# A later place for one pair of VectorE operations in an attention kernel, and one block of heads fewer in its seven-product scheme

## What was changed

Three things are done. In VectorE's loop over the heads, the reciprocal and scale of a head's second half (`prob_scales(h + 2, 1)`) move from the end of one pass, ahead of the additions of the projection, into the next pass, behind the first sums of the forms of attention. One turn of four heads by seven products becomes two turns of two heads done directly; the turns after the last of four use the two sets of buffers by turns, and half of the turned-back blocks are added in each of two turns. With one set of w_o forms fewer, group 1 makes none; x is read three tiles at a time, ahead of the group that uses them (tiles 0 to 2 for group 1, 3 to 5 for group 2, 6 and 7 for group 3), in place of three and a fourth that waited for a buffer.

```diff
-TURNS = (2, 2, 4, 4, 4, 4, 4, 4, 2, 2)
-BY_SEVEN = range(2, 8)
+TURNS = (2, 2, 4, 4, 4, 4, 4, 2, 2, 2, 2)
+BY_SEVEN = range(2, 7)
-W_TURNS = {1: 0, 2: 1, 3: 2, 8: 3, 9: 4, 10: 5}
+W_TURNS = {2: 0, 3: 1, 8: 2, 9: 3, 10: 4}
+W_BEFORE_X = 2
...
-    if n == LAST_TURN:
-        return [(kind, n - 1, t) for t in range(B) for kind in ("tile", "back")]
-    return [("tile", n - 1, t) for t in range(B)]
+    made = n - 1 - BY_SEVEN[-1]
+    return [(kind, n - 1, t) for t in range(B) for kind in ("tile", "back")
+            if kind == "tile" or made == 1 + t // HALF]
...
             for g in range(GROUPS):
                 if g == 1:
-                    load_wo(0, 0)
-                    load_wo(0, 1)
-                if g in (1, 2):
-                    for n in range(4 * (g - 1), 4 * g - 1):
+                    for n in range(3):
                         load_x_tile(n)
...
                     for t in places:
                         store_c11(g, t)
-                    if g in (1, 2):
-                        load_x_tile(4 * g - 1)
...
+                    if g in (1, 2):
+                        for n in range(3 * g, min(3 * g + 3, B)):
+                            load_x_tile(n)
+                    if g == 1:
+                        load_wo(0, 0)
+                        load_wo(0, 1)
                     for t in places:
                         store_c12(g, t)
...
                 if g in (1, 2):
-                    for b in range(4 * (g - 1), 4 * g):
+                    for b in range(3 * (g - 1), 3 * g):
                         x_moments(b)
...
                 if g == 3:
+                    for b in range(6, B):
+                        x_moments(b)
                     dve.wait_ge(x_moments_made, B)
...
                     sum_p4(h - 1)
                 elif summed:
                     sum_p5(h - 1)
+                if 1 < h and h + 1 < H:
+                    prob_scales(h + 1, 1)
                 if ahead:
                     negate_and_max(h + 2, 0)
...
                 if ahead:
                     negate_and_max(h + 2, 1)
-                    prob_scales(h + 2, 1)
                 for item in behind:
                     add_out(item)
```

More of the change, by code:

```diff
@@ L348, in piece_place @@
                 j = i - FIRST_OF[TURN_OF[i]]
-                if TURN_OF[i] in (0, LAST_TURN):
+                if TURN_OF[i] % 2 == 0:
                     return w_ring[j][:, 0, :].bitcast(F32R), w_ring[j][:, 1, :].bitcast(F32R)
@@ L358, in attn_place @@
             j = h - FIRST_OF[TURN_OF[h]]
-            both = forms if TURN_OF[h] in (0, LAST_TURN) else attn_std
+            both = forms if TURN_OF[h] % 2 == 0 else attn_std
             return both[:, 2 * j, :], both[:, 2 * j + 1, :]
@@ L505, in load_wo @@
             def load_wo(m, r):
-                if m in (0, 3):
+                if m in (0, W_BEFORE_X):
                     for i in range(STEPS):
-                        sp.wait_ge(t_lo_made[i], (0 if i == S_P1 else 1) + m // 3)
+                        sp.wait_ge(t_lo_made[i], (0 if i == S_P1 else 1) + m // W_BEFORE_X)
                     sp.wait_ge(first_t_lo, 2)
@@ L584, in _ @@
                     store_wo(W_TURNS[g - 1], (S_P6, S_P7, S_P4, S_P3))
-                if g > 1 and g in W_TURNS:
+                if g > 2 and g in W_TURNS:
                     load_wo(W_TURNS[g], 0)
@@ L912, in copy_x @@
                 if b == 0:
-                    act.wait_ge(form_lo_made, STEPS * 3)
+                    act.wait_ge(form_lo_made, STEPS * W_BEFORE_X)
                 if b == HALF:
-                    act.wait_ge(wo_stored[0], 16 * 6)
-                    act.wait_ge(wo_stored[3], 16 * 3)
+                    act.wait_ge(wo_stored[0], 32 * W_BEFORE_X)
+                    act.wait_ge(wo_stored[3], 16 * W_BEFORE_X)
                 for c in range(C):
@@ L991, in piece_hi @@
                 act.wait_ge(piece_loaded[n % 2], 16 * (n // 2 + 1))
-                if kind == "last" or TURN_OF[h] == LAST_TURN:
+                if kind == "last":
                     act.wait_ge(out_projected, done_with(BY_SEVEN[-1]))
+                elif TURN_OF[h] == BY_SEVEN[-1] + 1:
+                    act.wait_ge(out_projected, WO_FREE)
                 elif TURN_OF[h] > 1:
-                    act.wait_ge(out_projected, WO_FREE)
+                    act.wait_ge(out_projected, done_with(TURN_OF[h] - 2))
                 elif n == 0:
@@ L1008, in attn_rounded @@
                 act.wait_ge(attn_made, 2 * h + half + 1)
-                if TURN_OF[h] == LAST_TURN:
-                    act.wait_ge(out_projected, done_with(BY_SEVEN[-1]))
+                if TURN_OF[h] == BY_SEVEN[-1] + 1:
+                    act.wait_ge(out_projected, done_with(1))
                 elif TURN_OF[h] > 1:
-                    act.wait_ge(out_projected, done_with(1))
+                    act.wait_ge(out_projected, done_with(TURN_OF[h] - 2))
                 act.activation(attn_place(h)[0][:, half * BANK:(half + 1) * BANK], attended[half][:, :],
@@ L1361, in _ @@
                     for i in (1, 2):
-                        dve.wait_ge(wo_stored[i], 16 * 6)
+                        dve.wait_ge(wo_stored[i], 32 * W_BEFORE_X)
                     for k in range(3):
@@ L1461, in first_half_rest @@
                     block_lo(h, 0, S_P1)
+            last_tile = {}
             def add_tile(n, t):
@@ L1477, in add_tile @@
                 else:
-                    dve.wait_ge(out_added, COUNT["tile", 1, t] + 1)
+                    dve.wait_ge(out_added, last_tile[t] + 1)
                     ins = dve.tensor_tensor(acc[:, t, :], bank, acc[:, t, :], ALU.add)
                 ins.then_inc(out_added, 1)
+                last_tile[t] = m
             def add_back(n, t):
@@ L1484, in add_back @@
                 dve.wait_ge(out_projected, m + 1)
-                dve.wait_ge(out_added, COUNT["tile", n, t] + 1)
+                dve.wait_ge(out_added, last_tile[t] + 1)
                 dve.tensor_tensor(acc[:, t, :], out_bank[m % 2][:, :], acc[:, t, :], ALU.add).then_inc(out_added, 1)
+                last_tile[t] = m
             last_unit = {}
@@ L1583, in make_x1 @@
                 dve.wait_ge(out_projected, len(WORK) + t + 1)
-                dve.wait_ge(out_added, COUNT["back", LAST_TURN - 1, t] + 1)
+                dve.wait_ge(out_added, last_tile[t] + 1)
                 dve.tensor_tensor(acc[:, t, :], score[t % 2][:, :], acc[:, t, :], ALU.add).then_inc(x1_made, 1)
```

## The program it belongs to

```python
# x (8,128,512), ctx (8,128,512), H = 32 heads of DH = 128
h  = layernorm(x);  hn = rmsnorm(h, ln_weight)
q, k, v = hn @ w_q.T, ctx @ w_k.T, ctx @ w_v.T          # 512 -> 4096 each
s  = einsum('bqhd,bkhd->bhqk', q, k) + position_bias
p  = where(mask, softmax(where(mask, s, -inf)), 0)
a  = einsum('bhqk,bkhd->bqhd', p, v)                    # per head 1024 x 128
x1 = x + tanh(g0) * (h + a.reshape(1024, 4096) @ w_out.T)
y  = layernorm(x1)
out = x1 + tanh(g1) * (y @ W_base.T + b_base + delta(y))  # delta: top 2 of 8 rank-16 experts
```

## Where the time went without the edit

| what | value |
|---|---|
| median of 3 runs | 888.32 us |
| profiled execution: its own time, its span | 885.28 us, 883.4 us |
| busy: PE, VectorE, ScalarE, GpSimd | 831.7, 547.2, 460.6, 448.9 us |
| granted TensorE clock, 60 to 80 us | 0.84 (PE busy 12.76 of 20.00 us) |
| granted TensorE clock, 90 to 130 us | 0.96 (PE busy 36.03 of 40.00 us) |
| granted TensorE clock, 130 to 425 us | 1.00 (PE busy 295.00 of 295.00 us) |
| PE busy, 540 to 720 us (heads in turns of four) | 163.30 of 180.00 us |
| one 128x512 matmul to the next in the chain that ended last | 0.23 us |

### One profiled run, no edit

One profiled execution on the slowest core, in us unless ns is written; L12 is line 12 of the kernel. 1 busy time (PEld: TensorE's weight loads), 2 busy tenths in 40 slices (PEclk: granted clock), 3 DMA queues, 4 the chain that ended last, 5 costly groups with the idle time before them and its releaser, 6 DMA issues.

```text
span 883.4 us, 13382 instructions
## 1 busy us (share of the span) xinstructions
PE 831.7 (94%) x4298; PEld 694.1 (79%) x4298; DVE 547.2 (62%) x1316; ACT 460.6 (52%) x1109; POOL 448.9 (51%) x325
## 2 busy tenths in 40 slices
PE   8996989999999999999999998899998999899897
PEld 7785868888888888888878887777777777777786
DVE  6885565844343494756643666676667777755674
ACT  4645444645354464545533866666665565633332
POOL 0275435452625455262413766666666666643365
PEclk9998999999999999999999999999999999999999
DMA  6464969676364636869587986676767676741011
GB/s 238 166 233 145 373 250 347 247 264 229 117 215 144 201 124 216 286 252 361 223 300 256 326 291 222 230 263 235 248 221 253 236 260 231 249 163 50 10 37 60
DMA packets 108356, 193.70 MB, mean 219 GB/s; under 512 B 8704, under 2 KB 51840, under 8 KB 108288
## 3 DMA queue, kind: packets, MB, share of 16 engines
q1 hardware_dynamic: 108288, 192.86, 62.4%
HBM read 118.38 MB, written 74.45 MB: 218 GB/s over the span
## 4 chain that ended last, share of the span: by engine, by line
PE 60%; DVE 14%; POOL 9%; ACT 7%; issue 6%; DMA 3%; SPq 0%; DVEq 0%; ACTq 0%; POOLq 0%
PE chain L1669 9%; PE chain L1670 9%; PE chain L1671 9%; PE extra L1669 7%; PE extra L1671 7%; PE extra L1670 7%; ACT probs L984 4%; POOL forms L767 4%; DVE probs L1396 3%; POOL full_bias L735 3%; DVE acc_seven L1505 2%; DMA x_ring<-in_x 2%; PE chain L1818 1%; PE extra L1897 1%; DVE w_lo L1159 1%
## 5 line engine op out<-in xcount | busy, mean ns | idle before, releaser
L707 POOL TENSOR_TENSOR w_lo<-w_raw,w_hi 128x1024 fp32r<-128x1024 f32 x33 | 82.0, 2484 | 205.7 <-ACT w_hi L849 205.5
L984 ACT ACTIVATE probs<-probs,neg_max 128x128 f32<-128x128 f32 x256 | 99.6, 390 | 71.0 <-DVE neg_max L1396 71.0
L743 POOL TENSOR_TENSOR probs<-probs,prob_scale 128x512 f32<-128x512 f32 x64 | 66.7, 1042 | 103.6 <-DVE prob_scale L1407 101.7
L1669 PE MATMUL chain<-t_hi,w_hi 128*128 128x512 f32 x256 | 100.0, 391 | 0.0
L1671 PE MATMUL chain<-t_hi,w_lo 128*128 128x512 f32 x256 | 99.6, 389 | 0.0
L1670 PE MATMUL chain<-t_lo,w_hi 128*128 128x512 f32 x256 | 99.6, 389 | 0.0
L849 ACT ACTIVATE w_hi<-w_raw 128x1024 fp32r<-128x1024 f32 x59 | 62.4, 1059 | 67.7 <-PE extra L1671 57.2
L1897 PE MATMUL extra<-forms,w_ring 128*128 128x512 f32 x168 | 74.8, 445 | 23.0 <-DVE acc_seven L1505 17.5
L735 POOL TENSOR_TENSOR full_bias<-mask_bias,pos_bias 128x1024 f32<-128x1024 f32 x32 | 76.1, 2378 | 35.9 <-DVE neg_max L1396 18.5
L1669 PE MATMUL extra<-t_hi,w_hi 128*128 128x512 f32 x192 | 75.0, 390 | 1.0 <-DVE dve_out L1217 1.0
L1671 PE MATMUL extra<-t_hi,w_lo 128*128 128x512 f32 x192 | 74.7, 389 | 0.0
(11 more groups left out here) (219 smaller groups left out, 2065.8 us busy)
## 6 DMA issues: line engine op xcount, KB each, us to landing
w_ring<-wo_scr SPq DMA_DIRECT2D x42, 512.0 KB, 5.7
kT<-k_scr SPq DMA_DIRECT2D x32, 512.0 KB, 3.7
qT<-q_scr SPq DMA_DIRECT2D x32, 512.0 KB, 4.6
v<-v_scr SPq DMA_DIRECT2D x32, 512.0 KB, 4.3
v_scr<-dve_out SPq DMA_DIRECT2D x48, 256.0 KB, 4.1
wo_scr<-t_sum SPq DMA_DIRECT2D x24, 512.0 KB, 4.9
k_scr<-dve_out SPq DMA_DIRECT2D x48, 256.0 KB, 2.2
q_scr<-dve_out SPq DMA_DIRECT2D x48, 256.0 KB, 4.0
```

Of the source, the lines that this page charges most:

```text
L707: pool.tensor_tensor(w_lo[i][:, :], w_from[i][:, :], w_hi[i][:, :].bitcast(F32), ALU.subtract).then_inc(w_lo_made[i], 1)
L984: ins = act.activation(probs[p][:, b, :], probs[p][:, b, :], ACT.Exp, bias=neg_max[:, p, b:b + 1], scale=-1.0, accum_out=sums[:, p, b:b + 1])
L1669: pe.matmul(to, lh, rh, start=start, stop=False, skip_group_check=True)
```

## On the chip

New time over old: 0.9724, so faster.

The kernel after takes 864.34 us (median of 4 runs, 862.24 to 865.01) against 888.54 us (887.26 to 889.65): a ratio of 0.9724, 95% interval 0.9703 to 0.9745, 24.2 us less. The profiled execution after took 865.01 us, its slowest; the one before took 885.28 us, less than every timed one. So the two traces show only 20.2 us (spans 883.4 and 863.2).

A forecast was written before the change was run, and what follows sets the result against it. The prediction took the first half as TensorE full but for two holes, the second as bound by latency across engines. Terms 13 + 11 + 1 = 25 us off gave 863 us, with 850 to 876 holding 8 times in 10.

The forecast's parts named there:

- The first half: TensorE, full but for two holes in the first half, gets both back nearly whole: 12 to 15 us.
- both holes: TensorE's first-half waits for kept_u, 11.2 us, said to begin at a group's fourth x tile; VectorE stands 4.71 and 7.79 us.
- That first step: In the first half, a group's fourth x tile queues behind other transfers, VectorE's statistics wait, and TensorE waits 11.2 us.
- The order: VectorE's second-half loop: additions and next sums fill waits for exponentials, 0.4 to 0.6 us a head, 10 to 14 us.
- every second head is held by GpSimd: Second half: GpSimd's full_bias also holds every second head, so not all of VectorE's 33.9 us wait comes back.
- The direct turns: Second half: 12 more matmuls cost 2.8 us, but no attention forms and earlier end pieces: 3 us lost to 5 won.
- The way to the other side: Later scale holds GpSimd, delaying transposes 1 us over 28 heads; x loads delay weights: 895 us; slower given 0.04.

## Review

### Why the prediction was right, and which step of it was not

The main cause is double, and the halves are about equal. VectorE's order is worth 11.2 us by itself (876.63 against 887.86 us) and 14.1 us in the whole (878.42 without it, 864.34 with it). Making the w_o forms a group later is worth 11.1 us: with the same five sets, but the first two made in groups 1 and 2 in place of 2 and 3, the kernel took 875.4 us. Only loading the first set's blocks as early, with the forms still in groups 2 and 3, cost nothing (863.38 us).

**The first half, forecast at 12 to 15 us: the size nearly, the reason not.** The prediction said that both holes begin at the fourth x tile of a group, whose load comes late, and that loading the tiles by three ahead would close them, with no w_o work in group 1 beside it. That first step failed. With the x loads alone changed the kernel took 886.82 us, no difference (ratio 1.0, 0.9978 to 1.0022), and with everything but the x loads 865.1 us. VectorE's wait of 4.71 us for the fourth tile was only the one that ended last. In the kernel with the x loads alone changed, VectorE waited 3.69 us at the same place for ScalarE's w_hi (the rounded part of a weight form), which waited for GpSimd's sum of weights, whose load landed at 67.0 us; and then ScalarE, in program order, rounded three w_o forms, the last of them behind a sum of VectorE's, before it could copy out kept_u, the block product that TensorE waits for.

So the first hole is made by the w_o transfers ahead of the weights and by the forms: TensorE's wait in group 1 was 0.21 us without either, 2.54 us with the transfers, 6.92 us with both. The second hole, in group 2, has another cause that the prediction did not have either: ScalarE waits there for the second set's w_o blocks (5.41 us with the forms in groups 1 and 2), while in the kernel after group 2 makes the first set, with its blocks long loaded, and TensorE waits 0.77 us. A smaller wait of 2.50 us goes to group 3 with the second set. To the first score, TensorE's first matmul of the second half, the traces show 10.3 us between these two kernels (470.9 and 460.6 us), of which 8.3 us are waits for kept_u (13.1 and 4.8 us). The rest goes with the granted clock, 0.93 over 55 to 130 us with the forms in group 1, 1.00 without. That the change also moved the forms, which the prediction named only in passing, is what saved this term; that its size came out is in part luck.

**The order, forecast at 10 to 14 us: right.** The wait of VectorE for the exponentials ahead of the reciprocals fell from 62.7 to 13.7 us over the second half (430 us to the end), and TensorE's wait for the seven-product additions from 17.5 to 8.9 us. The forecast of 0.4 to 0.6 us a head was too high for the heads in turns of four: 0.31 us (21.08 to 20.46 us a pair). That every second head is held by GpSimd was right: from the scale of a pair's one head to its next maxima it takes 7.48 us before (605.31 to 612.79 us) and 7.47 us after (615.34 to 622.81 us), with GpSimd at work from 605.55 to 612.66 us and from 615.58 to 622.68 us; all the gain lies in the other head. In the traces the term's size held because the direct turns at the end gain more from the order: the end of the kernel behind the pairs of heads went from 161.8 to 150.7 us, 11.1 us, with five turns of four. With six it was only 1.9 us shorter, and there the trace does not show where all of the 11.2 us lies. So the size, too, is right with some luck: the gain per head was counted over heads that do not all gain alike.

**The direct turns, forecast between 3 us lost and 5 us won: right, and for a reason that was not given.** With the forms in group 1 and the new order, five turns took 875.4 us (ratio 0.9867 to the kernel before timed beside it); the order alone with six turns took 876.63 us (ratio 0.9864): no difference beyond the scatter. The 2.8 us that the prediction counted for 12 matmuls more do not show. In the traces, one execution each, the direct turns lose 5.5 us without the order, and with it they win 3.7 us. The two edits of the second half belong together.

**The way to the other side**, that a later scale on GpSimd delays the transposes by 1 us a head, did not occur: no wait of TensorE for the scale is among its costliest, and the time from one pair of heads to the next fell. Its 895 us was not worked out in full: 28 us on top of 863 are 891, and the other 4 us, for weights that the x loads delay, had no row behind them.

So the total was right since three terms came out near their sizes, one of them for another cause than the one named.

### What to carry to other kernels

The engine's wait that a timeline names is only the last of those that run side by side; before crediting its removal, look at what the next operation waits for if it is gone, as a wait of 4.71 us here hid one of 3.69 us. Where an engine runs its instructions in program order, an operation that waits for a slow partner belongs behind the work that is ready already, as long as its own consumer has slack; what that is worth depends on what stands behind it, 1.9 us or 11.1 us in the traces for the same edit at the end of this kernel. Where side work stands can matter more than how much of it there is: with the new order and a set of forms in group 1, six sets and five had the first score at 471.5 and 470.9 us, and the same five sets one group later at 460.6 us. Group 1 was the wrong place here since its weights came just in time, with GpSimd already waiting 3.69 us for them; whether a group with slack is always the right one is not shown.

### What the runs showed that was not expected

In the traces the two edits of the second half do not add up: the order is worth 7.5 us from the first score to the end with six turns of four and 17.5 us with five (420.1 to 402.6 us). In the times the two are nearer, 11.2 and 14.1 us, each uncertain by some 2 us, so the size of the difference stays open.

A hole costs more than its idle time. Ahead of its waits in the first half TensorE started matmuls 0.23 us apart. Behind the wait of 7.24 us in the kernel before, eleven of them came 0.43 us apart or more, 2.3 us lost; behind the wait of 2.50 us in the kernel after, eight came some 0.43 us apart, 1.6 us lost; behind the one of 0.77 us none did. About 0.2 us for each is what the lower of the granted clock's two levels costs here.

VectorE's low part of a weight form, 1.23 us when alone (at 124.75 us in the kernel after), took 2.45 us in group 1 with the forms there, and 2.49 us in the kernel after: so this is not the forms' doing. In the first it began at 70.86 us while GpSimd's sum ran from 69.89 to 72.24 us, and ended 1.07 us after that. The Trainium skill, page "SBUF — State Buffer", section "Who interferes with whom", says that a VectorE instruction with two SBUF inputs contends with a GpSimd instruction that reads SBUF, that the shared ports are an exclusive lock, and that the order of issue decides who is blocked. This case's trace agrees nearly: the second ran for 1.07 us behind the end of the first, a little under its usual length.

What stays open: the order alone gains 11.2 us in the times, of which the profiled executions show 7.5 us in the second half; the rest could not be placed. The first half also scatters by some 2 us between executions (first score at 469.4 and 471.5 us with the same first half).
